# Batch 0's query and key split on VectorE, its second group packed by ScalarE, and three experts' low parts ahead of the first tile

## The edit

In batch 0, VectorE does the sums and subtractions of the split, alternating between the two token groups, and ScalarE casts. VectorE packs group 0; ScalarE packs group 1, its keys into the other set's `kpack`. The pads of `qpack` are set at the start. The step order of batch 0 becomes pack 0, pack 1, kt 0, qt 0, kt 1, qt 1, and 6 dummy matmuls stand ahead of kt 1 in place of 13. In the expert part the low parts of experts 0 to 2 are made ahead of the first tile's columns, those of later experts one tile sooner; tile 0's expert number is loaded ahead of its row turns, and 6 dummy matmuls are added after them.

```diff
-    order = f_(0, "proj", ("split", 0), ("rope", 1), ("split", 1), ("pack", 0), ("kt", 0), ("pack", 1), ("kt", 1), ("qt", 0), ("qt", 1), "ctx")
+    order = f_(0, "proj", ("split", 0), ("rope", 1), ("split", 1), ("pack", 0), ("pack", 1), ("kt", 0), ("qt", 0), ("kt", 1), ("qt", 1), "ctx")
...
-WARM = {(0, "proj", 0): 11, (0, "kt", 0): 36, (0, "kt", 1): 13, (1, "at", 0): 6, (1, "wo", 0): 8, (2, "kt", 0): 14, (2, "kt", 1): 14,
-        (2, "t2", 0): 12, (3, "t2", 0): 12, "rows": 42}
+WARM = {(0, "proj", 0): 11, (0, "kt", 0): 36, (0, "kt", 1): 6, (1, "at", 0): 6, (1, "wo", 0): 8, (2, "kt", 0): 14, (2, "kt", 1): 14,
+        (2, "t2", 0): 12, (3, "t2", 0): 12, "rows": 42, "widen": 6}
...
+        def packed_keys(b, t):
+            return fronts["X"].kpack if (b, t) == (0, 1) else fr(b).kpack
...
+            pe.wait_ge(tables_made, 1)
+            first = expert(0)
             turn_rows(0)
-            pe.wait_ge(tables_made, 1)
             turn_rows(1)
+            for _ in range(WARM["widen"]):
+                mm(psS[:, 0, 0:F], warmb[:, 0:P], warmb[:], start=True, stop=True)
...
+            def sum_first(t):
+                F = fr(0)
+                dve.wait_ge(roped1, t + 1)
+                v.tensor_tensor(F.rt1[:, t, :], F.rt1[:, t, :], F.rt2[:, t, :], ALU.add).then_inc(summed1, 1)
+
+            def split_first():
+                F = fr(0)
+                for t in range(TT):
+                    dve.wait_ge(high1, t + 1)
+                    v.tensor_tensor(F.rt1[:, t, :], F.rt1[:, t, :], F.hib[:, t, :], ALU.subtract).then_inc(rest1, 1)
+                for t in range(TT):
+                    dve.wait_ge(mid1, t + 1)
+                    v.tensor_tensor(F.lob[:, t, :], F.rt1[:, t, :], F.midb[:, t, :], ALU.subtract).then_inc(low1, 1)
...
+                elif step == "split" and b == 0:
+                    sum_first(n)
+                    if n == TT - 1:
+                        split_first()
+                elif step == "pack" and b != 1 and (b, n) != (0, 1):
...
-            low_parts(0)
+            for e in range(3):
+                low_parts(e)
             columns(0)
             columns(1)
-            low_parts(1)
             weights()
...
-                if i + 2 < E:
-                    low_parts(i + 2)
+                if i + 3 < E:
+                    low_parts(i + 3)
...
-                    high_parts(b, n)
-                elif step == "pack" and b == 1:
+                    high_part(b, n)
+                    if b:
+                        middle_part(b, n)
+                    elif n == TT - 1:
+                        for t in range(TT):
+                            middle_part(b, t)
+                elif step == "pack" and (b == 1 or (b, n) == (0, 1)):
                     pack(b, n)
...
-                if step == "split":
+                if step == "split" and b:
                     split1(b, n)
```

More of the change, by code:

```diff
@@ L545, in decoder_kernel @@
         pads_made = sem("pads_made")
+        first_pads = sem("first_pads")
+        packed_k2 = sem("packed_k2")
+        packed_q2 = sem("packed_q2")
         banks = Banks([sem(f"filled{i}") for i in range(8)], [sem(f"emptied{i}") for i in range(8)])
@@ L757, in turn16, with wait_packed @@
                 fill(last, name)
+            def wait_packed(packed, second, b, t):
+                if (b, t) == (0, 1):
+                    pe.wait_ge(second, 1)
+                else:
+                    pe.wait_ge(packed, b * TT + t + 1 - int(b > 0))
             def turn_k(b, t):
@@ L761, in turn_k @@
                 warm((b, "kt", t))
-                pe.wait_ge(packed_k, b * TT + t + 1)
-                turn16((b, "kt", t), lambda j: fr(b).kpack[:, j, :, :].rearrange("p a c -> p (a c)"))
+                wait_packed(packed_k, packed_k2, b, t)
+                turn16((b, "kt", t), lambda j: packed_keys(b, t)[:, j, :, :].rearrange("p a c -> p (a c)"))
             def turn_q(b, t):
@@ L767, in turn_q @@
                 warm((b, "qt", t, 0))
-                pe.wait_ge(packed_q, b * TT + t + 1)
+                wait_packed(packed_q, packed_q2, b, t)
                 for s in range(2):
@@ L1079, in turn_rows, with expert, widen @@
                 last.then_inc(xe_filled, 1)
-            def widen(i):
+            def expert(i):
+                return pe.value_load(etab[0:1, i:i + 1], min_val=0, max_val=E - 1)
+            def widen(i, e):
                 if i < E:
@@ L1086, in widen @@
                     pe.wait_ge(hid_ready, i - 1)
-                e = pe.value_load(etab[0:1, i:i + 1], min_val=0, max_val=E - 1)
                 w = ew[:, bass.ds(e, 1), :].rearrange("p o c -> p (o c)")
@@ L1115, in narrow @@
                 last.then_inc(Y_filled, 1)
+            pe.wait_ge(tables_made, 1)
+            first = expert(0)
             turn_rows(0)
-            pe.wait_ge(tables_made, 1)
             turn_rows(1)
+            for _ in range(WARM["widen"]):
+                mm(psS[:, 0, 0:F], warmb[:, 0:P], warmb[:], start=True, stop=True)
             wide = {}
             for i in range(NTILE):
-                wide[i] = widen(i)
+                wide[i] = widen(i, expert(i) if i else first)
                 if i > 0:
@@ L1175, in pack @@
                 F = fr(b)
-                v.memset(F.qpack[:, t, :, 48:SLOT], 0.0)
+                if b:
+                    v.memset(F.qpack[:, t, :, 48:SLOT], 0.0)
                 def pack_q(lo, k, src):
@@ L1310, in front @@
                     energy_max(b)
-                elif step == "pack" and b != 1:
+                elif step == "split" and b == 0:
[3 more added lines that the diff above has]
+                elif step == "pack" and b != 1 and (b, n) != (0, 1):
                     pack(b, n)
@@ L1503, in _ @@
             v.memset(warmb[:], 0.0).then_inc(warmb_made, 1)
+            v.memset(fr(0).qpack[:, :, :, 48:SLOT], 0.0).then_inc(first_pads, 1)
             for x in "YX":
@@ L1597, in exp2, with high_part @@
                 empty(ins, name)
-            def high_parts(b, t):
+            def high_part(b, t):
                 F = fr(b)
@@ L1602, in high_parts, with middle_part @@
                 a_.copy(F.hib[:, t, :], F.rt1[:, t, :]).then_inc(high1, 1)
+            def middle_part(b, t):
+                F = fr(b)
                 act.wait_ge(rest1, b * TT + t + 1)
@@ L1608, in pack @@
                 F = fr(b)
-                if t == 0:
+                if b == 0:
+                    act.wait_ge(first_pads, 1)
+                elif t == 0:
                     act.wait_ge(pads_made, 1)
@@ L1619, in pack @@
                 act.wait_ge(low1, b * TT + t + 1)
+                keys = packed_keys(b, t)
                 for a in range(2):
@@ L1622, in pack @@
                         for sl in slots:
-                            last = a_.copy(F.kpack[:, :, a, sl * 8:sl * 8 + 8], src[:, t, 512:640].rearrange("p (h d) -> p h d", d=HD1))
-                last.then_inc(packed_k, 1)
-                pack_q(5, 1, F.lob).then_inc(packed_q, 1)
+                            last = a_.copy(keys[:, :, a, sl * 8:sl * 8 + 8], src[:, t, 512:640].rearrange("p (h d) -> p h d", d=HD1))
+                last.then_inc(packed_k if b else packed_k2, 1)
+                pack_q(5, 1, F.lob).then_inc(packed_q if b else packed_q2, 1)
             def exp1(b, g, uses):
```

## The program it belongs to

```python
q1, q2 = jnp.split(x @ wq.T, 2, axis=-1)          # the same for k1, k2
q1, k1 = _apply_rope(q1, cos, sin), _apply_rope(k1, cos, sin)   # and q2, k2
s1 = einsum('bhqd,bhkd->bhqk', q1, k1) * scale + causal         # and s2
aw = softmax(s1) - lam_full * softmax(s2)
...
for e in range(E):                                # after the top-2 gate
    h = jax.nn.silu(xt @ w1[e]) * (xt @ w3[e])
    out = out + w[:, e:e + 1] * (h @ w2[e])
```

## The kernel as it stood

| what | value |
|---|---|
| median of 3 runs | 865.18 us |
| the profiled execution, its own time | 862.27 us |
| its span in the profile | 860.2 us |
| TensorE matmuls busy | 743.3 us (86%) |
| VectorE busy | 485.6 us (56%) |
| ScalarE busy | 341.6 us (40%) |
| GpSimd busy | 286.0 us (33%) |
| chain that ended last | TensorE 59%, VectorE 20%, ScalarE 7%, GpSimd 5% |

### One profiled run, no edit

One profiled execution on the slowest core, in us unless ns is written; L12 is line 12 of the kernel. 1 busy time (PEld: TensorE's weight loads), 2 busy tenths in 40 slices (PEclk: granted clock), 3 DMA queues, 4 the chain that ended last, 5 costly groups with the idle time before them and its releaser, 6 DMA issues.

```text
span 860.2 us, 12921 instructions
## 1 busy us (share of the span) xinstructions
PE 743.3 (86%) x4739; PEld 496.5 (58%) x4739; DVE 485.6 (56%) x1126; ACT 341.6 (40%) x696; POOL 286.0 (33%) x290
## 2 busy tenths in 40 slices
PE   8868788996887999979689989788889878999995
PEld 3524333354643555855445568477778646888884
DVE  5688775546775634767475343666562257844422
ACT  1266434633324564223345622345661062232221
POOL 6130000007424132415822312547752224533221
PEclk9989999999889999979999999999999979999999
DMA  9920003120000000000000000600013701111104
GB/s 239 234 63 2 9 4 147 26 75 26 3 5 3 3 1 1 13 1 19 9 1 4 2 1 0 220 26 0 1 34 114 245 25 50 51 53 52 44 31 152
DMA packets 31260, 42.85 MB, mean 50 GB/s; under 512 B 3744, under 2 KB 22944, under 8 KB 30944
## 3 DMA queue, kind: packets, MB, share of 16 engines
q1 hardware_dynamic: 28080, 33.51, 13.4%
q0 software_dynamic: 2976, 8.17, 3.0%
q10 hardware_dynamic: 144, 0.36, 0.1%
HBM read 27.00 MB, written 14.63 MB: 48 GB/s over the span
## 4 chain that ended last, share of the span: by engine, by line
PE 59%; DVE 20%; ACT 7%; POOL 5%; issue 5%; DMA 2%; SPq 2%; DVEq 0%; ACTq 0%; POOLq 0%
DVE negmX L1210 5%; PE psK L1113 5%; PE psK L1007 3%; PE psA L849 3%; PE psS L1094 2%; PE psS L1096 2%; PE psS L1095 2%; PE psS L793 2%; PE psK L945 2%; PE psS L732 2%; PE psK L989 2%; PE psS L1007 2%; PE psA L1007 2%; PE psS L790 2%; SPq L634 1%
## 5 line engine op out<-in xcount | busy, mean ns | idle before, releaser
L1210 DVE TENSOR_REDUCE negmX<-psS 128x4 f32<-128x1024 f32 (+1 forms) x62 | 74.6, 1220 | 22.9 <-PE psS L793 22.1
L1635 ACT ACTIVATE PTX<-psS 128x1024 f32<-128x1024 f32 x66 | 66.2, 1035 | 28.2 <-PE psS L823 25.2
L1854 POOL TENSOR_TENSOR rc3Y<-sm3Y,neg 128x4 f32<-128x4 f32 x24 | 24.3, 1012 | 132.3 <-ACT P3Y L1710 126.5
L1710 ACT ACTIVATE P3Y<-psK,mx3Y 128x128 f32<-128x128 f32 x96 | 39.1, 419 | 69.5 <-DVE mx3Y L1386 69.5
L1846 POOL TENSOR_TENSOR rbY<-rbY,rope3s 128x512 f32<-128x512 f32 x30 | 38.5, 1282 | 72.0 <-ACT rbY L1698 72.0
L1834 POOL TENSOR_TENSOR rstd<-var,neghalf 128x2 f32<-128x2 f32 x8 | 5.6, 706 | 142.9 <-DVE var L1278 142.8
L1881 POOL DMA_INDIRECT xg<-xs_dram,gidx x23 | 27.2, 1182 | 53.0 <-DVE xel L1534 49.7
L1113 PE MATMUL psK<-ew,hT 128*128 x184 | 43.5, 380 | 0.8 <-ACT hT L1756 0.8
L1554 DVE TENSOR_TENSOR hid<-sil,psS 128x512 f32<-128x512 f32 x23 | 15.8, 687 | 49.7 <-PE psS L1096 49.7
L1850 POOL TENSOR_TENSOR QK3Y<-raY,rbY 128x512 f32<-128x512 f32 x30 | 40.0, 1333 | 7.7 <-DVE raY L1369 3.3
L945 PE MATMUL psK<-nTY,wq 128*128 128x256 f32 x144 | 37.2, 409 | 4.3 <-DVE raY L1369 4.3
(11 more groups left out here) (494 smaller groups left out, 1929.9 us busy)
## 6 DMA issues: line engine op xcount, KB each, us to landing
ew<-in_e SPq DMA_DIRECT2D x24, 512.0 KB, 7.4
xs_dram<-zrow SPq DMA_DIRECT2D x1, 8256.0 KB, 41.3
wq<-in_w3q SPq DMA_DIRECT2D x1, 2048.0 KB, 10.1
wo<-in_w3o SPq DMA_DIRECT2D x1, 2048.0 KB, 8.4
yg<-y_dram SPq DMA_DIRECT2D x8, 256.0 KB, 4.8
out<-acc SPq DMA_DIRECT2D x8, 128.0 KB, 1.8
xTsX<-in_xT SPq DMA_DIRECT2D x3, 256.0 KB, 3.4
xsX<-in_x SPq DMA_DIRECT2D x3, 256.0 KB, 2.7
```

Of the source, the lines that this page charges most:

```text
L1210: empty(v.tensor_reduce(fr(b).negm[:, half, t, :, s, j:j + pairs], two(banks.of(name)).rearrange("p (a j k) -> p a j k", a=2, j=pairs), AX ...
L1635: empty(a_.activation(F.PT[:, (3 * g + c) % PTN, :], two(banks.of(name)), ACT.Exp, scale=HD1 ** -0.5), name)
L1710: ins = a_.activation(S.P3[:, i, a, lo:hi], scores[:, lo:hi], ACT.Exp, bias=S.mx3[:, i, 2 * t + k:2 * t + k + 1], accum_out=S.sm3[:, i, 2 ...
```

## Measured

The kernel needs nearly the same time, 0.39% less.

The changed kernel takes 861.26 us (median of 20 runs, 858.51 to 866.63), the kernel before 865.13 us (20 runs). The ratio is 0.9961, 95% interval 0.9945 to 0.9977: faster by 0.4%, which is 3.9 us by the medians and 3.4 us by the ratio. The time lies inside the forecast range, but the forecast gain was 7.4 us, about twice as much.

A forecast was written before the change was run, and what follows sets the result against it. Up to the first scores, batch 0 was taken as one chain with TensorE waiting. Gains of 5.5 (earlier scores), 1.4 (third tile) and 0.5 (load and dummies) sum to 7.4 us, from 865.2 to 857.8 us, range 852.5 to 862.

The forecast's parts named there:

- The front part: Batch 0 up to the first scores: sums and subtractions on VectorE, casts on ScalarE; scores start about 5.5 us earlier.
- ScalarE is then the limit: Batch 0 before the scores: ScalarE finishes packing group 1 and evacuates two query blocks and one key block by about 28.4 us.
- The price of a 640-wide f32 subtraction: Batch 0's split on VectorE: estimated at 0.76 us, from 1.22 us for a 1024-wide one.
- That all of the front part's gain is carried to the end: After batch 0's scores start: what follows waits only for engines, so all of the 5.5 us is carried.
- the danger named in the forecast: Batch 0's score stretch: clock falls to half, costing over 7.4 us, ending near 868 us; slower by over 1%: chance 0.05.
- The third tile's wait: Expert part: the 1.44 us wait for VectorE's low part of the weights goes; counted as 1.4 us gained.
- Tile 0 at full clock: Expert part, 716 to 721 us: if the clock stays up instead of 0.66 granted, about 1.5 us comes back.
- the six added dummy matmuls hold TensorE about 0.6 us longer than the 0.72 us of issue that they replace: Start of the experts: a cost of about 0.6 us; with tile 0's clock gain, the pair counted as 0.5 us gained.

## Looking back

### Why the prediction was right in direction and wrong in size

The main cause of the measured outcome: batch 0's new split and packing gain about 5.3 us, and the reordered start of the experts gives about half of it back, because 42 dummy matmuls now stand behind a wait for VectorE's tables. With the front part alone the kernel took 859.0 us against 864.3 us before and 861.6 us for the whole change on the same chip: minus 5.3 us and plus 2.6 us. With the whole change, but the dummies put back ahead of that wait, it took 857.7 us.

**The front part: right in size, one link wrong.** It was forecast that the sums and subtractions on VectorE, and the second group's packing on ScalarE, would start the scores 5.5 us earlier, with ScalarE's evacuations last. They started 6.17 us earlier (27.76 against 33.93 us), with ScalarE's evacuation as the last link. Of the 6.17 us, 0.51 us was there before the split began (first rotation at 8.60 against 9.11 us), which leaves 5.66 us. The link that was wrong is "ScalarE is then the limit": its packing of the second group was off the chain, which ran through TensorE's turns and 6 dummy matmuls (1.29 us), and ScalarE waited 0.84 us for them. The price of a 640-wide f32 subtraction, estimated at 0.76 us, was 0.83 us, and the key copies fell from 3.88 to 1.23 us with GpSimd quiet. Three of these copies took 1.72 us beside GpSimd and 0.39 us without. The Trainium skill, "SBUF — State Buffer", section "SBUF: two separate sides", states that GpSimd and a VectorE operation in a two-port mode take a shared port pair as an exclusive lock. The two durations agree with that rule, if the copies run in such a mode.

**That all of the front part's gain is carried to the end: nearly, and partly by luck.** TensorE was granted a mean 0.72 over 34 to 46 us, where it had 1.00 before. The lead shrank there from 6.17 to 5.05 us, and VectorE waited for score matmuls. That the clock would cost something in this stretch was the danger named in the forecast, at over 7.4 us; it cost 1.1 us. That 5.3 us remained of a forecast 5.5 is thus two misses that offset each other: a start 0.7 us better than forecast, and 1.1 us lost to the clock. Over whole runs the front part alone is not clocked lower than before: mean granted clock 0.953 for both (9 and 21 runs).

**The third tile's wait: right.** It was forecast that with the low parts of three experts' weights made ahead by VectorE, the third tile would no longer wait 1.44 us for them, and it does not. The kernels with three experts' low parts made ahead show no wait there, the one without them 1.54 us. From the second to the third tile it is 3.44 us in place of 5.14.

**Tile 0 at full clock: right.** The six dummy matmuls added after the row turns were to keep TensorE's clock up. 716 to 721 us ran at 1.00 in place of 0.66. From tile 0 to tile 1 it is 3.11 us in place of 4.58, 1.47 us back where 1.5 us was forecast. The four traces with the 6 added dummies and the moved load show tile 0 at full clock, the two without them do not.

**The step that failed is the price of the reordered start, "the six added dummy matmuls hold TensorE about 0.6 us longer than the 0.72 us of issue that they replace".** It counted the load of the first expert's number as 0.72 us removed, and its new place at nothing. The six dummies themselves cost less than forecast: from the first row turn to tile 0 it is 3.24 us in place of 3.03. But the wait for the tables, which the load needs, stood between the first and second row turns; it now stands ahead of the 42 dummies, which sit inside the first row turn. They start 5.71 us after the last rank matmul (TensorE's last real work ahead of the experts) in place of 1.30. They were already the last thing to end before the first row turn, so that turn came 17.50 us after the rank matmul in place of 13.25. This term of 4.25 us was not in the sum, which had 0.5 us of gain for the load and the six dummies together (its own parts, 1.5 less 0.6, come to 0.9). In the traces the parts add up: 4.25 us lost at the row turn and 0.21 at the six dummies, 1.47 and 1.70 us won back over the next two tiles, and 0.8 us lost at the end, of which more below. So the expert part, forecast at minus 1.9 us, came out at plus 2.1 us in the profiles and plus 2.6 us in the medians. With the dummies put back ahead of that wait the first row turn came 13.07 us after the rank matmul, and the kernel took 857.7 us, 6.6 us under before, close to the 7.4 us that was forecast for the whole.

**What it was not.** VectorE's additional low parts slowed GpSimd's first gather, from 0.99 to 1.95 us in one trace of the changed kernel and to 1.15 us in the other. But with the dummies first and the gather at 2.07 us the first row turn still came 4.43 us sooner. The slow gather was hidden behind the dummies.

Of the small terms two stay open. From the start of the last tile to the end of the span it was 32.3 to 32.4 us in both traces of the changed kernel and in the one with the dummies first, against 31.5 us before and with the front part alone, and 31.6 us with two of the low parts late again. So these 0.8 us come with the low parts ahead of the first tile. The granted clock over 840 to 861 us was 0.75 to 0.86 in the three traces and 0.87 to 0.90 in the others; how the one leads to the other is not shown. And in the changed kernel the first gather started 10.39 us after the last rank matmul (10.06 us in the second trace), against 9.13 us with the dummies first and the same low parts. Its cause was not tried. It did not matter, as the dummies ended later.

### What to carry to other kernels

When an instruction is hoisted, hoist in thought every wait that must stand before it, and ask what now queues behind that wait on the same in-order engine. A block of dummy matmuls that looks free is work with an end: if it ends last before the real work, each microsecond by which it starts late is lost, and the row to read is the idle time before it. Separate the halves of a combined change: here the front part alone was 2.6 us faster than both together, and the repair of the other half could then be tried by itself (857.7 us, against 861.6 us).

### What the runs showed of the hardware

The load of an expert's number from an index table into a register of TensorE showed as 1.03 us of issue after the table was written (1.00 us in the second trace); before, the same load cost 0.72 us ahead of tile 0. The wait that stands before it held all later matmuls, dummies too: they started 5.71 us after the rank matmuls in place of 1.30.

GpSimd's indirect gather took 0.98 us alone and 1.15, 1.95 and 2.07 us in three traces beside VectorE's 1,024-wide f32 subtractions, which have both inputs in SBUF. The Trainium skill, "SBUF — State Buffer", section "SBUF: two separate sides", names VectorE operations with two SBUF inputs among those that block GpSimd where it reads SBUF. By that rule the gather, which reads its row numbers there, waits; the trace agrees, with 0.98 us once the low parts were moved away.

The granted clock tracks the time within one kernel. Taking the time at half clock as twice (1 minus the mean granted clock) times the span, the kernel before has on average 80 us of it (21 runs), the changed kernel 87 us (12 runs on that chip, and 87 us in the 20 others), and the kernel with the dummies first 79 us (7 runs). Single executions of one kernel differ by about 20 us in this. A straight line through the runs gives an estimate of 0.25 us of span per us at half clock for the kernel before, and of 0.37 and 0.23 us for the 12 and the 20 runs of the changed one, so the runs show no difference between the two kernels in it. How much of the 2.6 us that the reordered start costs goes by way of the clock was not separated.
